# A graph layer with routed experts: residual rows gathered in the expert loop and finished rows scattered to the output

## What was changed

The shared expert's residual rows are stored to a table in DRAM in five parts while the shared expert runs. The expert loop gathers, beside the token rows, the residual rows of the tile; VectorE adds them to the product in PSUM, in place of ScalarE's copy, and GpSimd scatters the finished rows to the output by token number. Empty slots get the place 2500, which the scatter's bounds check leaves out. The pass `write_result` and the copy of the index on GpSimd are dropped, and GpSimd's loop is written out.

```diff
...
 PART_LOADS = 4
 EW = F + HEADS
 RECS = 4
+RESIDUAL_STORES = 5
 BIG = 1e38
 SMALLEST = 1e-15
...
             in_turns(nc.scalar, TURNS, ((0, lay_weights),), TURN)
-def route_and_share(nc, a, const, ffn, x_sb, sums, denominators, spare, raw_space, tokens, tab_x, lists):
+def route_and_share(nc, a, const, ffn, x_sb, sums, denominators, spare, raw_space, tokens, tab_x, tab_r, residual_out, lists):
...
             sp.wait_ge(scattered, 1)
             for j, one in enumerate(lists):
                 sp.dma_start(listed[:, j, :], one.rearrange("(c p) o -> c (p o)", p=P)).then_inc(s["listed_in"], 16)
+            per = NB // RESIDUAL_STORES
+            for i in range(RESIDUAL_STORES):
+                sp.wait_ge(s["y_added"], (i + 1) * per)
+                sp.dma_start(tab_r[i * per * L:(i + 1) * per * L, :].rearrange("(t p) f -> p t f", p=L), x_sb[:, i * per:(i + 1) * per, :]).then_inc(residual_out, 16)
         @block.gpsimd
         def _(pool):
...
             link(v.tensor_tensor(listed_f[:, :], listed[:, 0, :], listed[:, 1, :], ALU.min))
             for j in range(2, RECS):
                 link(v.tensor_tensor(listed_f[:, :], listed_f[:, :], listed[:, j, :], ALU.min))
-            v.tensor_scalar(listed_f[:, :], listed_f[:, :], float(N - 1), None, ALU.min).then_inc(s["listed_set"], 1)
+            v.tensor_scalar(listed_f[:, :], listed_f[:, :], float(N), None, ALU.min).then_inc(s["listed_set"], 1)
             dve.wait_ge(s["ids_turned"], 1)
-            v.tensor_copy(tokens["id"][:, :], ps_ids)
+            v.tensor_copy(tokens["place"][:, :], ps_ids)
+            v.tensor_scalar(tokens["id"][:, :], ps_ids, float(N - 1), None, ALU.min)
         @block.tensor
         def _(pe):
...
             in_turns(sc, PAIRS, ((1, gelu), (0, keep_again)), 2)
-def run_experts(nc, const, ffn, tokens, tab_x, tab_y):
+def run_experts(nc, const, ffn, tokens, tab_x, tab_r, residual_out, out):
     ident = const["ident"]
     LAST = TOKEN_TILES - 1
...
         def sem(name):
             return ctx.enter_context(nc.semaphore(name))
-        index, rows = sb("token_index", [P, 1], I32), sb("token_rows", [P, F])
+        rows, residual = sb("token_rows", [P, F]), sb("residual", [P, F])
         x_t, hidden_t = sb("token_x_t", [P, KF, P]), sb("hidden_t", [P, INNER // P, P])
         gate, hidden, y = sb("swiglu_gate", [P, INNER]), sb("hidden", [P, INNER]), sb("token_y", [P, F])
         ps_t, ps_up, ps_h, ps_y = ps("ps_tx"), ps("ps_up"), ps("ps_hidden"), ps("ps_y")
-        names = "index_set gathered turned kept up_done tanh_set gated hidden_set h_turned h_kept y_done y_kept y_free y_out".split()
+        names = "gathered residual_in turned kept up_done tanh_set gated hidden_set h_turned h_kept y_done y_set y_out".split()
         s = {n: sem(f"expert_{n}") for n in names}
         block = ctx.enter_context(nc.Block())
-        @block.sync
-        def _(sp):
-            with nc.sync.Fori(0, TOKEN_TILES) as t:
-                sp.wait_ge(s["y_kept"], t + 2)
-                sp.dma_start(tab_y[DS(t * P, P), :], y[:, :]).then_inc(s["y_out"], 16)
-                sp.wait_ge(s["y_out"], t * 16 + 16)
-                sp.sem_inc(s["y_free"], 1)
         @block.gpsimd
         def _(pool):
-            with nc.gpsimd.Fori(0, TOKEN_TILES) as t:
-                pool.wait_ge(s["turned"], t + 1)
-                pool.nop(nofuse=True)
-                nc.gpsimd.tensor_copy(index[:, :], tokens["id"][:, DS(t, 1)]).then_inc(s["index_set"], 1)
-                pool.wait_ge(s["index_set"], t + 1)
-                pool.nop(nofuse=True)
-                nc.gpsimd.indirect_dma_start(rows[:, :], None, tab_x, bass.IndirectOffsetOnAxis(ap=index[:, 0:1], axis=0)).then_inc(s["gathered"], 16)
+            for t in range(TOKEN_TILES + 2):
+                if t < TOKEN_TILES:
+                    pool.wait_ge(s["turned"], t + 1)
+                    nc.gpsimd.indirect_dma_start(rows[:, :], None, tab_x, bass.IndirectOffsetOnAxis(ap=tokens["id"][:, t:t + 1], axis=0)).then_inc(s["gathered"], 16)
+                if t == 0:
+                    pool.wait_ge(residual_out, 16 * RESIDUAL_STORES)
+                if 1 <= t <= TOKEN_TILES:
+                    if t >= 2:
+                        pool.wait_ge(s["y_set"], t)
+                    nc.gpsimd.indirect_dma_start(residual[:, :], None, tab_r, bass.IndirectOffsetOnAxis(ap=tokens["id"][:, t - 1:t], axis=0)).then_inc(s["residual_in"], 16)
+                if t >= 2:
+                    pool.wait_ge(s["y_set"], t)
+                    nc.gpsimd.indirect_dma_start(out, bass.IndirectOffsetOnAxis(ap=tokens["place"][:, t - 2:t - 1], axis=0), y[:, :], None,
+                                                 bounds_check=N - 1, oob_is_err=False).then_inc(s["y_out"], 16)
+            pool.wait_ge(s["y_out"], 16 * TOKEN_TILES)
         @block.vector
         def _(dve):
             v = nc.vector
-            for n in ("turned", "h_turned", "hidden_set"):
+            for n in ("turned", "h_turned", "hidden_set", "y_set"):
                 dve.sem_inc(s[n], 1)
-            with v.Fori(0, TOKEN_TILES) as t:
+            def activate(t):
                 dve.wait_ge(s["tanh_set"], t + 1)
                 v.scalar_tensor_tensor(gate[:, :], gate[:, :], 1.0, ps_up[:, 0:INNER], ALU.add, ALU.mult).then_inc(s["gated"], 1)
                 dve.wait_ge(s["gated"], t + 1)
                 dve.wait_ge(s["h_turned"], t + 1)
                 v.tensor_tensor(hidden[:, :], ps_up[:, INNER:2 * INNER], gate[:, :], ALU.mult).then_inc(s["hidden_set"], 1)
+            def add_residual(t):
+                dve.wait_ge(s["y_done"], t + 2)
+                dve.wait_ge(s["residual_in"], t * 16 + 16)
+                if not isinstance(t, int) or t > 0:
+                    dve.wait_ge(s["y_out"], t * 16)
+                v.tensor_tensor(y[:, :], ps_y[:, :], residual[:, :], ALU.add).then_inc(s["y_set"], 1)
+            activate(0)
+            activate(1)
+            add_residual(0)
+            with v.Fori(2, TOKEN_TILES) as t:
+                activate(t)
+                add_residual(t - 1)
+            add_residual(LAST)
         @block.tensor
         def _(pe):
...
             def down(t):
                 e = expert(t)
                 pe.wait_ge(s["h_kept"], t + 2)
-                pe.wait_ge(s["y_kept"], t + 1)
+                pe.wait_ge(s["y_set"], t + 1)
                 for half in range(INNER // P):
                     ins = t_.matmul(ps_y[:, :], hidden_t[:, half, :], ffn["down"][:, DS(e, 1), half, :].rearrange("p o f -> p (o f)"), start=half == 0, stop=half == INNER // P - 1)
                 ins.then_inc(s["y_done"], 1)
...
-            for n in ("kept", "h_kept", "y_kept", "y_free", "up_done", "y_done"):
+            for n in ("kept", "h_kept", "up_done", "y_done"):
                 act.sem_inc(s[n], 1)
             def keep_x(t):
...
                 act.wait_ge(s["h_turned"], t + 2)
                 act.wait_ge(s["y_done"], t + 1)
                 sc.copy(hidden_t[:, :, :].rearrange("p k n -> p (k n)"), ps_h[:, 0:INNER]).then_inc(s["h_kept"], 1)
-            def keep_y(t):
-                act.wait_ge(s["y_done"], t + 2)
-                act.wait_ge(s["y_free"], t + 1)
-                sc.copy(y[:, :], ps_y[:, :]).then_inc(s["y_kept"], 1)
             keep_x(0)
             tanh(0)
...
             with sc.Fori(1, LAST) as t:
                 tanh(t)
                 keep_x(t + 1)
-                keep_y(t - 1)
                 keep_hidden(t)
             tanh(LAST)
-            keep_y(LAST - 1)
             keep_hidden(LAST)
-            keep_y(LAST)
-def write_result(nc, tokens, x_sb, tab_y, out):
-    BUFFERS = 4
...
-    tab_x, tab_y = dram("token_rows_in", [N, F]), dram("token_rows_out", [TOK_ROWS, F])
+    tab_x, tab_r = dram("token_rows_in", [N, F]), dram("residual_rows", [N, F])
...
-        tokens = {"slot": sb("token_slot", [L, NB], I32), "expert": sb("token_expert", [1, TOKEN_TILES], I32), "id": sb("token_id", [P, TOKEN_TILES], I32)}
-        route_and_share(nc, a, const, ffn, x_sb, sums, denominators, sums_space[:, EXPERTS * INNER // P * F:NB * F], weights_space, tokens, tab_x, token_lists)
-        run_experts(nc, const, ffn, tokens, tab_x, tab_y)
-        write_result(nc, tokens, x_sb, tab_y, out)
+        tokens = {"slot": sb("token_slot", [L, NB], I32), "expert": sb("token_expert", [1, TOKEN_TILES], I32), "id": sb("token_id", [P, TOKEN_TILES], I32),
+                  "place": sb("token_place", [P, TOKEN_TILES], I32)}
+        residual_out = sem("residual_out")
+        route_and_share(nc, a, const, ffn, x_sb, sums, denominators, sums_space[:, EXPERTS * INNER // P * F:NB * F], weights_space, tokens, tab_x, tab_r, residual_out, token_lists)
+        run_experts(nc, const, ffn, tokens, tab_x, tab_r, residual_out, out)
```

## The program it belongs to

```python
xn = _layernorm(x)                                    # x: 2500 x 512, float32
x = x + gat(xn, edge_index) + slice_attention(xn)     # 80000 edges, 8 heads
# then the expert layer, on xf = _layernorm(x): 2500 tokens
logits = xf @ gate_w.T                                # 8 experts, one is chosen (K = 1)
wts, idx = jax.lax.top_k(logits, 1)
wts = jax.nn.softmax(wts, axis=-1)                    # of one value: 1
h = silu(xf @ w1[e].T) * (xf @ w3[e].T)               # e: the token's expert, inner width 256
y = h @ w2[e].T
y = y + gelu(xf @ sw1.T) @ sw2.T                      # shared expert, every token
x = x + y
```

## Baseline

| | |
|---|---|
| time, median of 3 runs | 3130.05 us (3127.78 to 3132.26) |
| profiled execution | 3126.72 us, span 3124.8 us |
| granted TensorE clock over the span | 0.926 of full speed |
| TensorE / VectorE / GpSimd busy share of the span | 84% / 76% / 48% |
| row gather of the expert loop (L1787) x27, median from issue to landing | 3.5 us |
| gather of the last pass (L1909) x20, median from issue to landing | 7.5 us |
| 2942 to 3072 us: TensorE busy 104.24 us, clock 0.95, DMA 83 GB/s | |
| 3072 to 3124.8 us: TensorE busy 0, DMA 164 GB/s | |

### Its profile

One profiled execution on the slowest core, in us unless ns is written; L12 is line 12 of the kernel. 1 busy time (PEld: TensorE's weight loads), 2 busy tenths in 40 slices (PEclk: granted clock), 3 DMA queues, 4 the chain that ended last, 5 costly groups with the idle time before them and its releaser, 6 DMA issues. The chain is left out here.

```text
span 3124.8 us, 64541 instructions
## 1 busy us (share of the span) xinstructions
PE 2633.1 (84%) x17311; PEld 1774.0 (57%) x17312; DVE 2362.2 (76%) x5057; ACT 869.0 (28%) x1655; POOL 1511.9 (48%) x1562
## 2 busy tenths in 40 slices
PE   2399989699999999999995079999999998688990
PEld 2266654577777777777773045555555554575440
DVE  3567833699999999999998988888888888622111
ACT  0143330255555555555552000000000000231220
POOL 0233210466666666666662067777777777130113
PEclk6699999899999999999998589999999999679995
DMA  4011222766666666666666057777777777520224
GB/s 132 4 60 61 62 80 87 146 172 172 173 174 173 173 173 173 173 174 174 173 172 215 1 166 211 209 211 209 210 210 210 209 210 201 160 83 15 77 80 142
DMA packets 181568, 461.65 MB, mean 148 GB/s; under 512 B 50534, under 2 KB 66338, under 8 KB 180739
## 3 DMA queue, kind: packets, MB, share of 16 engines
q0 software_dynamic: 116400, 372.54, 43.0%
q1 hardware_dynamic: 55105, 83.86, 8.3%
q10 hardware_dynamic: 10002, 4.53, 0.6%
HBM read 413.88 MB, written 46.86 MB: 147 GB/s over the span
## 5 line engine op out<-in xcount | busy, mean ns | idle before, releaser
L1056 POOL DMA_INDIRECT rows_v<-target_rows,edge_dst x672 | 674.6, 1004 | 443.5 <-PE ps_heads L1158 337.9
L1384 PE MATMUL ps_sum<-messages,node_onehot 128*125 128x512 f32 x1344 | 739.9, 639 | 77.8 <-DVE messages L1360 70.7
L1339 POOL DMA_INDIRECT rows_e<-message_rows,edge_dst x672 | 635.3, 945 | 344.7 <-issue 203.8
L1105 DVE SCALAR_TENSOR_TENSOR z<-w_abs,corner 128x256 f32<-128x256 f32 x1344 | 560.2, 478 | 0.0
L1131 PE MATMUL ps_u<-edge_space,source_onehot_t 125*128 x4032 | 506.8, 275 | 5.5 <-DVE rows_v L1091 4.4
L1360 DVE TENSOR_TENSOR messages<-rows_e,ps_beside 128x1024 f32<-128x1024 f32 x336 | 410.3, 1221 | 102.7 <-DMA rows_e<-message_rows,edge_dst 97.4
L1091 DVE TENSOR_TENSOR rows_v<-rows_v,ps_u 128x520 f32<-128x520 f32 x672 | 436.8, 691 | 40.5 <-DMA rows_v<-target_rows,edge_dst 23.1
L1385 PEld LDWEIGHTS ps_den<-edge_space,node_onehot 128*125 128x125 f32 x1344 | 252.6, 188 | 325.5 <-issue 325.5
L1131 PEld LDWEIGHTS ps_u<-edge_space,source_onehot_t 125*128 125x128 bf16 x4032 | 388.6, 97 | 62.3 <-issue 6.1
L1176 ACT ACTIVATE w_abs<-ps_w 128x1024 f32<-128x1024 f32 x336 | 343.9, 1024 | 212.0 <-PE ps_w L1146 212.0
L1146 PE MATMUL ps_w<-ident,rows_v 128*128 128x128 f32 x2688 | 367.6, 280 | 0.0
(11 more groups left out here) (391 smaller groups left out, 2838.7 us busy)
## 6 DMA issues: line engine op xcount, KB each, us to landing
scores<-score SPq DMA_DIRECT2D x1344, 8.0 KB
edge_space<-in_L_ffn_w_dram SPq DMA_DIRECT2D x24, 512.0 KB, 4.4
rows_v<-target_rows,edge_dst POOLq DMA_INDIRECT x672
rows_e<-message_rows,edge_dst POOLq DMA_INDIRECT x672, 3.7
source_parts<-edge_space SPq DMA_DIRECT2D x20, 380.9 KB
edge_space<-source_parts SPq DMA_DIRECT2D x4, 1904.3 KB
token_rows_out<-token_y SPq DMA_DIRECT2D x27, 256.0 KB, 2.8
edge_space<-scores SPq DMA_DIRECT2D x2, 2688.0 KB, 24.0
```

The source lines that it names most:

```text
L1056: nc.gpsimd.indirect_dma_start(rows[q][:, j, :], None, tab_v, bass.IndirectOffsetOnAxis(ap=edge["dst"][:, tile:tile + 1], axis=0)).then_in ...
L1105: ins = v.scalar_tensor_tensor(z[h][:, c, :], w_abs[h][:, c, :], corner[:, c:c + 1], w_abs[h][:, c, :], ALU.subtract, ALU.mult)
L1339: nc.gpsimd.indirect_dma_start(rows[q][:, j, :], None, tab_e, bass.IndirectOffsetOnAxis(ap=edge["dst"][:, tile:tile + 1], axis=0)).then_in ...
L1384: nc.tensor.matmul(ps_sum[h][:, :], onehot[h][:, j, :], messages[h][:, j, :], start=j == 0, stop=j == GROUP - 1)
```

## Expected

TensorE was taken to bound the old loop; the change closes a chain through GpSimd's sends. 95 us lost less 59 us saved gave 3166 us; a few us for the clock made 3172 us, range 3138 to 3225 us.

## On the chip

Slower: a run takes 2.4% more time than it did.

The changed kernel takes 3204.45 us (median of 8 runs, 3197.64 to 3214.96) for 3128.92 us before (median of 8): a ratio of 1.0243, 95% interval 1.0224 to 1.0261. It is slower by 75.5 us.

A forecast was written before the change was run, and what follows sets the result against it.

The forecast's parts named there:

- The last pass and what replaces it: End of the kernel: dropping the 66 us last pass, less some 7 us for a last add and scatter, saves about 59 us.
- The closed chain: Expert loop: add, residual gather, scatter, row gather and turn in sequence make a tile 10.4 us for 6.6, 95 us over 25 tiles.
- The clock: Expert loop: TensorE idles about 4 us a tile, and a partly lower clock adds a few us more.
- A tile at the low clock throughout: Expert loop, TensorE's work twice as long: a tile would take some 13 us and the kernel 3230 us.
- The residual stores: Stores of residual rows during the shared expert: mostly hidden under it; no size given.
- The way to a faster kernel that the prediction named: Expert loop: rows land in 3.0 us without send gaps, tile 8.0 us, kernel 3107 us; chance of faster 0.10.

## Afterwards

### Why the prediction was right on the direction and short on the size

The change makes the kernel slower by 75.5 us (3128.92 to 3204.45 us). The forecast was slower, 3172 us, in a range of 3138 to 3225 us: the direction is right and the time lies in the range, 32 us above the forecast. **The main cause is the order in which GpSimd sends the three transfers of a tile.** The gather of the next token rows stands behind the residual gather and the scatter, and both wait for VectorE's add of an earlier tile. So each tile runs through turn, down product, add, residual gather, scatter, row gather, landing and turn one after another: 11.7 us where TensorE's work alone set 6.6 us in the kernel before. Shown by a run that only sent the token rows ahead of that wait, with the same transfers: a tile took 6.6 us, and the kernel 3076.39 us, 128 us less and 1.8% below the kernel before.

Step by step:

- **The last pass and what replaces it: forecast 59 us saved, measured 57.2 us.** From the last product to the end it was 69.9 us before and is 12.7 us now. The closeness is in part luck, as two sizes were off the same way. The 66 us taken for the old pass began at its first gather, 4.1 us after the product was ready. The 7 us taken for the new end are 12.7 us. The last add waits until the scatter of the tile before it has landed, as there is one output buffer, and starts 2.1 us after the product's end; from the send of the last scatter to the end of the span it is 9.1 us. The gain is real: with the token rows sent first it is 13.1 us from the last product to the end.
- **The closed chain: right in mechanism and nearly in sum.** Forecast were 10.4 us a tile at the full clock; with three unused matmuls in the wait, which held the clock at 1.00, it was 10.15 us. The near sum is in part luck, as two terms erred against each other: the row gather was taken at 4.5 us to its landing and took 3.45 us from send to turn, and the way from turn to add was taken at 2.35 us from a loop that does not wait, and took 3.16 us behind a turn that waits.
- **The clock: the term that was mis-sized.** Forecast were "a few us". TensorE now waits 2.4 to 4.2 us for token rows in each tile from the fourth on (87.0 us in all, with 8.4 us before the first turn), and the expert stage has a granted clock of 0.79 for 0.98 before, which is a mixture of its two levels, 2.4 GHz and 1.2 GHz: the down product took 3.78 us in one tile and 1.88 us in another. The forecast had this from the first products of the loop before, where after 5.19 us of idleness the four matmuls of a turn took 1.12 us in place of 0.60 us, but it did not carry it over to a wait in every tile. A tile at the low clock throughout was put at some 13 us and the kernel at 3230 us; the measured 11.7 us lie between. With the wait filled by three unused matmuls the clock was 0.97 over the stage and the kernel took 3171.45 us, 33 us less, and with five 3171.39 us. From first turn to last product the stage took 183.4 us before, 308.5 us after, and 275.7 us with the three unused matmuls. So about 33 of the 125 us that the stage grew by are the clock, and about 92 us the chain (forecast 95 us). The Trainium skill, page "TensorE: Matmul & The Clock Gate", section "HAM oscillation — how this bites in real kernels", tells of a matmul kernel whose waits for DMA between groups of matmuls bring the half-rate clock back for each group; this trace agrees, with 0.78 from 2992 to 3042 us, where the wait stands in each tile, and 1.00 in the same stretch where the token rows are sent first and the wait is gone.
- **The residual stores: said to hide mostly under the shared expert; they do but for some 3 us.** From the last add of the shared expert to the first turn it is 10.48 us for 7.24 us before: the first token rows were turned 7.14 us after their send where it was 3.37 us. The last add itself comes 1.95 us later, which is less than the 6.2 us by which it varies among the profiles of the changed kernel and its four variants. The last store of 1000 KB was issued 2.6 us ahead of that gather. That the store delays the gather is read from this order alone; no run took the store away.
- **The way to a faster kernel that the prediction named**, landings of 3.0 us and no gaps between sends, did not come: the gaps stayed at 0.30 us and where a turn waited, it stood 3.2 to 4.1 us behind the send of its rows.

The rival cause, that three transfers a tile and a scatter with bounds check are too much for the DMA engines, is refuted: with the token rows first the same bytes passed at 112 GB/s in a stretch of 50 us where the changed kernel moved 64 GB/s. The fit in "DMA: Bandwidth & Descriptors" of the Trainium skill, section "Anatomy of one DMA — SWDGE (gpsimd) path", 2.0 us plus the bytes over 436 GB/s, gives an estimate of 2.6 us for 256 KB; the changed kernel's median from issue to landing for the row gather is longer, 3.4 us, and the measurement decides.

A run that only moved the residual gather behind the row gather took 3181.13 us, 23 us less than the changed kernel: the order alone moves the time. It took 0.70 us a tile off the way from add to row gather, where the send that left it was worth 1.25 us, as the scatter then started 0.57 us later behind the add than the residual gather had.

Terms together: 57.2 us saved at the end, 92 us lost to the chain, 33 us to the clock and 5 us ahead of the loop (of which 1.95 us may be variation): 73 us between the two profiles.

### What to carry to other kernels

When several transfers are sent by one engine in program order, look at what each send waits for and put the one that the next tile's first work needs ahead of every wait for this tile's last work; its own condition (here the finished turn) had been met long before. Removing a pass is worth what the ends show, but the loop that takes over its work has to be read as a cycle: add up one round with the waits in it, and then read TensorE's granted clock for a loop that waits in each round, since here that added a third to the price of the chain.

### What the runs showed of the hardware

- A scatter of product rows sent right after GpSimd's wait for the add started 0.82 to 0.84 us behind the add's end (3187.95 to 3188.77 us at the end of the changed kernel), a gather in the same place 0.27 us behind it. The sends themselves take 1.03 us and 0.94 us.
- A matmul of 128 rows and 512 columns in float32 is two records in the trace: five of them are ten, and took 4.45 us, 0.89 us each. Counting records as matmuls halves the time of a filler.
- A turn that waited for its rows is followed by the down product 0.97 us after its start, 0.31 us of it idle for nothing that the profile shows (three unused matmuls in the wait, at the full clock); without the wait it is 0.43 us.
- Over the stretch from 2992 to 3042 us, TensorE waited 0.8 to 1.0 us before each turn in the run with three unused matmuls and its granted clock was 1.00; in the changed kernel it waited 2.65 to 3.48 us and the clock was 0.78.
